# Statistics of the next batch in the last units of the output stage, its Fourier pieces in the first 48, its projection wholly beside the layer

## The chip, the cores and the metric

The kernel runs on one core of one Trainium2 chip. The metric is the device time of one execution in microseconds (us). TensorE is called PE in the profile, VectorE DVE, ScalarE ACT, GpSimd POOL; SyncE (SP) issues most of the DMAs and ACT the rest. The core has 16 DMA engines.

## The reference

Input `x` is 4 batches of 256 channels of 256x256 pixels in float32. Two layers follow one another; cut to what matters:

```python
# layer 0: a radial/angular gain on the spectrum of 16 mixed channels
xp  = einsum('bchw,mc->bmhw', x, w_in)             # 256 -> 16 channels
fs  = fftshift(fft2(xp, norm='ortho'))
enh = (abs(fs) + EPS) * gain * exp(1j * angle(fs))
x1  = x + einsum('bmhw,cm->bchw', ifft2(ifftshift(enh)).real, w_out)
# layer 1
mu, var = mean(x1, axis=(1, 2, 3)), var(x1, axis=(1, 2, 3))   # one pair per batch
y = (x1 - mu) * rsqrt(var + EPS) * gn_w + gn_b
y = 2x2 mean pool of y;  y, gate = einsum(w_in, y)             # 128x128 pixels
y = silu(depthwise 3x3 conv(y))
y = 0.5 * (bidirectional scan over rows + over columns) * sigmoid(gate)
out = x1 + bilinear_resize(einsum(w_out, y))                   # back to 256x256
```

The mean and the variance of a batch need the finished Fourier result of that batch, and nothing of layer 1 can start before them.

## The kernel before

Each engine has a queue written out by hand, and the engines meet only by semaphores. The work of a batch `b` falls into these parts:

- **A**, projection: 64 *halves* (1 MB of `x` each, in a ring of `SLOTS` = 6 buffers). A half is squared and summed on ACT (`square`), pooled 2x2 on DVE (`pool_rows`, `pool_cols`), and every second half TensorE projects the pair to 2x16 channels (`project`); `proj_d` and `pool_d` keep the results in HBM.
- **B**, Fourier: `PIECES` = 76 pieces, of which 64 hold TensorE work: for each of 16 channels `fwd1`, `fwd2`, `inv1`, `inv2` (eight 128x256 passes each), with copies out of PSUM on ACT (`after_piece`) and the gain on DVE for two channels at a time (`shape_gain`). `fwd1` and `inv1` write PSUM bank 6, `fwd2` and `inv2` bank 7. The order of pieces is fwd1, inv1, fwd2, inv2 (of an older channel), and so on. The result goes to `xe_d`.
- **Statistics**: 8 steps. Each loads 0.5 MB of `xe_d` and 0.5 MB of `proj_d` (SP, `load_stats`), multiplies by two small matrices (PE, `gram`, `twice`), and pools and sums on DVE. After the last step come the sums (`tot_in`), the mean and variance in some twenty tiny DVE instructions, and the pooled result split into three bfloat16 parts (`part_a`, `part_b`, `part_c`), which SP stores to `ps_d` in six DMAs of 0.5 MB (`ps_out`). The layer reads them back as `st`, and PE and POOL wait for that.
- **Layer**: 71 steps on 128x128 pixels: conv and scans of rows in the first 36, scans of columns and the gate in the rest. Each column step loads 0.5 MB of `pool_d`.
- **E**, output: 64 units; a unit loads 1 MB of `x`, PE computes 2x4 banks (`wup`, `wxe`), DVE adds, ACT stores 1 MB of `out`. ACT also loads `sum_d`, `gate_d` and `xe_d`.

The order of stages is A(0), B(0), then for each batch D(b) and E(b), with a barrier of all engines between stages (`phase`). D is the statistics followed by the layer of batch b. Work of the next batch (`other`) is woven in: its halves into D, its Fourier pieces into E:

```python
def halves_in_stats(it):
    return [it]
TAIL = (8, 9, 10, 11)
def halves_in_layer(s):
    if s < 32:
        return [12 + s]
    return range(44 + 20 * (s - 32) // 36, 44 + 20 * (s - 31) // 36) if s < 68 else []
def pieces_of(i):
    return range(PIECES * i // 64, PIECES * (i + 1) // 64)
```

So 12 halves of the next batch lie beside the statistics (8 in the steps, 4 in `TAIL`), 32 in the first 32 layer steps, 20 in the 36 steps after. In E, ACT issues the store of unit i-1 (which waits for DVE's adds) ahead of the copies of the pieces of unit i. The last batch has no `other`.

Of the kernel before, what the change touches and what calls it, by code (L numbers as in the profile page):

```python
# [32 lines left out]
CM = 16  # L33
# [144 lines left out]
def build(nc, B, x, out, t):  # L178
    ctx = ExitStack()
    with ctx:  # L180
# [162 lines left out]
        def _(sp):  # L343
# [71 lines left out]

            for k, (kind, b, other) in enumerate(order):
# [5 lines left out]
                if kind == "B":  # L422
                    start_fourier(b)
                    for i in range(PIECES):
                        around_piece(b, i)
                if kind == "D":
                    for q in range(2):
                        sp.wait_ge(s[f"xe_out{q}"], 128 * (b + 1))
                        sp.wait_ge(s[f"proj_out{q}"], 256 * (b + 1))
                        sp.wait_ge(s[f"pool_out{q}"], 256 * (b + 1))  # L430

                    def load_stats(it):
                        if it >= 2:
                            sp.wait_ge(s["st_done"], 8 * b + it - 1)
                        for dst, src in ((xe_t[it % 2], xe_d[b]), (xq_t[it % 2], proj_d[b, CM:2 * CM])):
                            sp.dma_start(dst, src.rearrange("m (g n) -> g m n", g=8)[:, :, it * 1024:(it + 1) * 1024])\
                              .then_inc(s[f"st_in{it % 2}"], 16)
                    load_stats(0)
                    load_stats(1)
                    for it in range(8):  # L440
                        if other is not None:
                            for a in halves_in_stats(it):
                                half_step(other, a)
                        if it + 2 < 8:
                            load_stats(it + 2)
# [17 lines left out]
                    if other is not None:  # L463
                        for a in TAIL[:2]:
                            half_step(other, a)
                    for n, (sem, src) in enumerate((("part_a", 0), ("part_a", 0), ("part_a", 0), ("part_b", 1), ("part_b", 1), ("part_c", 2))):
                        i = (0, 3, 5, 1, 4, 2)[n]
# [832 lines left out]
```

## Time and profile before

| | us |
|---|---|
| median of three runs | 4925.38 (4918.55 to 4936.22) |
| the profiled execution | 4918.13 |
| its span | 4916.2 |
| PE busy | 3885.6 (79% of the span) |
| DVE busy | 3328.5 (68%) |
| ACT busy | 1676.6 (34%) |
| DMA, mean over the span | 266 GB/s |

The kernel is a row of stages with different limits, so the busy shares of the whole say little. The stage borders are read in the trace from the first instructions after each barrier: D(0) begins at 562.3 us, E(0) near 1197, D(1) at 1697.8, D(2) at 2825.7, D(3) at 3957.6, E(3) near 4450. "DMA" in a table of stretches is the mean busy share of the 16 DMA engines, PEclk the granted TensorE clock as a share of full speed.

### The profile page before, as it was taken

The page shows a single profiled execution, that of the slowest core. Times are in us where ns is not written, and L with a number is a line of the kernel's source. Part 1 is how long each engine was busy: PE and PEld are TensorE (multiplying, and loading weights), DVE is VectorE, ACT ScalarE, POOL GpSimd, SP SyncE. Part 2 cuts the span into 40 slices and gives each one's busy share as a digit, 9 for nine tenths or more (in the row PEclk, how much of TensorE's full clock was granted, in tenths as well). Part 3 has the DMA queues.
Part 4 walks back from the last instruction along what each step waited for, and adds up shares of the span by engine and source line. Part 5 has one row for each costly group of instructions (what it writes and reads, how often), then busy time and mean ns, then how long its engine had stood idle before and what let it go on. Part 6 is the DMA issues. An engine that isn't in the chain of part 4 may idle for free.

```text
span 4916.2 us, 40015 instructions
## 1 busy us (share of the span) xinstructions
PE 3885.6 (79%) x12884; PEld 1690.6 (34%) x12884; DVE 3328.5 (68%) x4760; ACT 1676.6 (34%) x2310; POOL 407.4 (8%) x428
## 2 busy tenths in 40 slices
PE   3336659987989749987889848999788949997777
PEld 2004414422444314432444313433344414432222
DVE  2344448887767638888777646889767726897665
ACT  1453236675111026667011025668111103472000
POOL 0000000001211000000212100000211100002221
PEclk9568879998999879999999979999898979999888
DMA  5883377777989877778888967778888853357888
GB/s 168 317 317 114 102 245 259 256 262 273 343 316 330 301 229 274 259 255 305 306 326 328 334 209 265 263 245 305 300 321 328 322 191 100 107 188 270 336 337 339
DMA packets 361453, 1308.74 MB, mean 266 GB/s; under 512 B 36646, under 2 KB 71462, under 8 KB 295710
## 3 DMA queue, kind: packets, MB, share of 16 engines
q1 hardware_dynamic: 226078, 869.92, 51.8%
q10 hardware_dynamic: 135168, 436.26, 23.7%
q8 instruction: 106, 1.74, 0.1%
q14 instruction: 101, 0.83, 0.0%
HBM read 840.47 MB, written 465.58 MB: 266 GB/s over the span
## 4 chain that ended last, share of the span: by engine, by line
PE 51%; DMA 14%; DVE 11%; issue 8%; ACT 5%; ACTq 1%; POOL 1%; SPq 0%; DVEq 0%; POOLq 0%
PE bank L688 11%; PE bank L656 11%; PE bank L621 7%; DMA Y<-proj_d 5%; DMA Z<-gate_d 5%; PE bank L691 4%; PE bank L639 3%; PE bank L642 3%; DVE ring L1256 3%; PE bank L545 2%; PE bank L577 2%; PE bank L585 2%; DMA Z<-pool_d 2%; PE bank L567 2%; PE bank L558 2%
## 5 line engine op out<-in xcount | busy, mean ns | idle before, releaser
L688 PE MATMUL bank<-Z,wup 128*128 128x512 f32 x2048 | 997.1, 629 | 153.2 <-DVE ring L1256 63.3
L1256 DVE TENSOR_TENSOR ring<-ring,bank 128x1024 f32<-128x1024 f32 x512 | 601.6, 1216 | 391.2 <-PE bank L691 380.1
L621 PE MATMUL bank<-Z,wpool 128*128 128x512 f32 x1024 | 501.6, 613 | 155.8 <-issue 104.3
L688 PEld LDWEIGHTS bank<-Z,wup 128*128 128x128 f32 x2048 | 398.2, 200 | 646.5 <-issue 500.8
L656 PE MATMUL bank<-Y,taps 128*128 128x512 f32 x1280 | 570.9, 592 | 4.3 <-ACT Y L833 4.3
L710 ACT ACTIVATE Z<-ring 128x2048 bf16<-128x2048 f32 x256 | 488.2, 1907 | 216.4 <-ACT Z L717 79.0
L545 PE MATMUL bank<-ring,wproj 128*32 128x512 f32 x2048 | 307.5, 727 | 225.3 <-DMA ring<-in_x 164.4
L986 DVE TENSOR_TENSOR Z<-ring 128x1024 f32<-128x1024 f32 x256 | 312.2, 1220 | 242.8 <-DMA ring<-in_x 240.5
L908 POOL TENSOR_TENSOR Y<-Y,Z 128x512 f32<-128x512 f32 x128 | 163.3, 1276 | 3204.7 <-DMA Z<-gate_d 3204.6
L621 PEld LDWEIGHTS bank<-Z,wpool 128*128 128x128 f32 x1024 | 194.1, 193 | 456.4 <-issue 377.8
L656 PEld LDWEIGHTS bank<-Y,taps 128*128 128x128 f32 x1280 | 240.5, 188 | 315.2 <-issue 307.3
L639 PE MATMUL bank<-Y,wscan 128*128 128x512 f32 x512 | 310.4, 688 | 16.0 <-ACT Y L830 16.0
L1183 DVE TENSOR_TENSOR_SCAN Z<-Z 128x516 f32<-128x516 f32 x256 | 311.9, 1218 | 0.0
L1176 DVE TENSOR_TENSOR_SCAN Z<-Z 128x516 f32<-128x516 f32 x256 | 309.3, 1208 | 0.0
L642 PE MATMUL bank<-Y,wscan 128*128 128x512 f32 x512 | 300.3, 668 | 1.8 <-DVE Z L1171 1.8
L691 PE MATMUL bank<-Z,wxe 32*128 32x512 f32 x2048 | 300.2, 657 | 0.0
L1164 DVE SCALAR_TENSOR_TENSOR Z<-Y,vec,Z 128x512 f32<-128x512 f32 x384 | 286.7, 747 | 3.0
L607 PE MATMUL bank<-Y,gram 128*128 128x512 f32 x128 | 94.6, 831 | 210.2 <-DMA Y<-proj_d 210.2
L833 ACT ACTIVATE Y<-bank,stat 128x512 f32<-128x512 f32 x128 | 99.7, 779 | 430.0 <-PE bank L623 430.0
L816 ACT ACTIVATE Z<-bank,vec 128x512 f32<-128x512 f32 x256 | 176.1, 688 | 198.5 <-PE bank L639 122.8
L1164 DVE SCALAR_TENSOR_TENSOR Z<-Y,vec,bank 128x512 f32<-128x512 f32 x128 | 95.6, 747 | 210.1 <-PE bank L656 210.1
L1171 DVE SCALAR_TENSOR_TENSOR Z<-bank,vec,Z 128x512 f32<-128x512 f32 x256 | 190.0, 742 | 66.5 <-ACT Z L819 64.9
(162 smaller groups left out, 4387.5 us busy)
## 6 DMA issues: line engine op xcount, KB each, us to landing
ring<-in_x SPq DMA_DIRECT2D x512, 1024.0 KB, 8.6
out<-ring ACTq DMA_DIRECT2D x256, 1024.0 KB, 10.7
Z<-pool_d SPq DMA_DIRECT2D x256, 512.0 KB, 4.8
pool_d<-Z SPq DMA_DIRECT2D x128, 512.0 KB, 4.1
proj_d<-Z ACTq DMA_DIRECT2D x128, 256.0 KB
sum_d<-Z SPq DMA_DIRECT2D x128, 256.0 KB, 4.3
gate_d<-Z ACTq DMA_DIRECT2D x128, 256.0 KB, 4.6
Z<-sum_d ACTq DMA_DIRECT2D x128, 256.0 KB, 5.5
```

Of the source, the lines that this page charges most:

```text
L545: last = mm(bank[32 * k:32 * k + 32, 7, :], wproj[:, h, :], src[k // 2][:, a:a + 512], start=h == 0, stop=h == 1)
L621: mm(dst, wpool[:, h, o * P:(o + 1) * P], pl[j % 2][:, h, :], start=h == 0, stop=False)
L639: mm(bank[:, 2 + q, :], wscan[:, 2 * col, :], rhs, start=True, stop=True).then_inc(s["z_ps"], 1)
L642: mm(bank[:, 4 + q, :], wscan[:, 2 * col + 1, :], rhs, start=True, stop=True).then_inc(s["v_ps"], 1)
L656: last = mm(bank[:, i % 2, :], taps[:, n, :], rhs, start=n == 0, stop=n == len(TE_TAPS) - 1)
L688: mm(bank[:, 2 * pair[e] + m, :], wup[:, h * P:(h + 1) * P], up[p % 2][:, a:a + 512], start=True, stop=False)
L691: last = mm(bank[:, 2 * pair[r // 2] + r % 2, :], wxe[g32, p % 2, h * P:(h + 1) * P], xe_c[p // 2 % 2][g32, :], start=False, stop=True)
L710: A(junk, src, ACT.Square, accum_out=sum_xx[b % 2][:, a:a + 1]).then_inc(s["square_done"], 1)
L986: tt(vr, xr[:, :, 0, :], xr[:, :, 1, :], ALU.add).then_inc(s["ve_pool"], 1)
L1164: stt(rows4(conv[i % 2]), src, dw[:, tap:tap + 1], rows4(acc), ALU.mult, ALU.add).then_inc(s["ve_conv"], 1)
L1183: v.tensor_tensor_scan(out=fsc[q][:, 0:SCAN], data0=keep[q][:, 0:SCAN], data1=take[q][:, 0:SCAN], initial=0.0, op0=ALU.mult, op1=ALU.add)
L1256: tt(xv, xv, bank[:, 2 * pair:2 * pair + 2, :].rearrange("p k n -> p (k n)"), ALU.add).then_inc(s["added"], 1)
```

## The change

The statistics of batch b leave D(b). For batch 0 they stand at the end of B(0), with nothing woven in. For the later ones they stand in E(b-1): the first two loads in unit 49 of SP's queue, one step in each of units 51 to 58, the sums in unit 59, the variance and the parts in units 61 and 62, and the six stores of the parts after the last unit. The statistics now use PSUM banks 6 and 7 in every step (before, four banks in turn), so a step's matmuls wait for the DVE work of the step before. The Fourier pieces, before spread over 64 units, go into the first 48. D is the layer alone; all 64 halves of the next batch lie beside it: 32 in the first 32 steps, and 32 instead of 20 in the 36 steps after.

```diff
-def halves_in_stats(it):
-    return [it]
-TAIL = (8, 9, 10, 11)
 def halves_in_layer(s):
     if s < 32:
-        return [12 + s]
-    return range(44 + 20 * (s - 32) // 36, 44 + 20 * (s - 31) // 36) if s < 68 else []
+        return [s]
+    return range(32 + 32 * (s - 32) // 36, 32 + 32 * (s - 31) // 36) if s < 68 else []
 def pieces_of(i):
-    return range(PIECES * i // 64, PIECES * (i + 1) // 64)
+    return range(PIECES * i // 48, PIECES * (i + 1) // 48) if i < 48 else ()
+FIRST_STAT = 51
+def stat_of(i):
+    return [i - FIRST_STAT] if 0 <= i - FIRST_STAT < 8 else []
...
 # SP, stage D: the waits for xe_out and proj_out, load_stats and the ps_d stores go
-                    load_stats(0)
-                    load_stats(1)
-                    for it in range(8):
...
 # SP, stage E
+                            if i == FIRST_STAT - 2:
+                                start_stats(other)
+                                load_stats(other, 0)
+                                load_stats(other, 1)
+                            for it in stat_of(i - 1):
+                                if it + 2 < 8:
+                                    load_stats(other, it + 2)
                         load_upto(use_of["E", b, i] + SLOTS - 2)
                     if other is not None:
+                        store_parts(other)
...
 # PE, stage E
                             for m in pieces_of(i):
                                 fourier(other, m)
+                            for it in stat_of(i):
+                                gram_step(other, it)
+                            if i == FIRST_STAT + 10:
+                                total(other)
...
+            def gram_step(b, it):
+                q = it % 2
+                pe.wait_ge(s[f"st_in{q}"], 32 * (4 * b + it // 2 + 1))
+                if it:
+                    pe.wait_ge(s["st_done"], 8 * b + it)
...
 # ACT, stage E: split_a in unit 60, split_b in unit 62
 # DVE, stage E: the step ahead of the adds of its unit
+                        if other is not None:
+                            for it in stat_of(i):
+                                stat_step(other, it)
                         xs = x_ready(dve, "E", b, i)
                         dve.wait_ge(s["up_ps"], u + 1)
...
+                            if i == FIRST_STAT + 8:
+                                stat_sums(other)
+                            if i == FIRST_STAT + 10:
+                                stat_variance(other)
+                            if i == FIRST_STAT + 11:
+                                stat_norm(other)
```

PE's queue in the output stage E(0), around the Fourier pieces of the middle units. A unit is one `wup` row and one `wxe` row; a `fwd` or `inv` row is a piece. Before:

```order
L688 MATMUL bank<-Z,wup 128x512 x4
L691 MATMUL bank<-Z,wxe 128x512 x4
L558 MATMUL bank<-fwd,Z 128x256 x4
L688 MATMUL bank<-Z,wup 128x512 x4
L691 MATMUL bank<-Z,wxe 128x512 x4
L577 MATMUL bank<-inv,Z 128x256 x4
L688 MATMUL bank<-Z,wup 128x512 x4
L691 MATMUL bank<-Z,wxe 128x512 x4
```

and now, in PE's queue at the same channels:

```order
L694 MATMUL bank<-Z,wup 128x512 x4
L697 MATMUL bank<-Z,wxe 128x512 x4
L558 MATMUL bank<-fwd,Z 128x256 x4
L577 MATMUL bank<-inv,Z 128x256 x4
L694 MATMUL bank<-Z,wup 128x512 x4
L697 MATMUL bank<-Z,wxe 128x512 x4
L567 MATMUL bank<-fwd,Z 128x256 x4
L694 MATMUL bank<-Z,wup 128x512 x4
```

More units hold two pieces, and here the two write the same PSUM bank: over the stage there are 8 units with two working pieces before (4 of them in the same bank) and 19 now (9 in the same bank).

SP's queue, the end of E(0) and the begin of D(1). L380 is a load of `x` for E, L376 one for a half, L436 (now L426) a load for the statistics. Before:

```order
L380 DMA ring<-in_x 128x2048 x21
L376 DMA ring<-in_x 128x2x1024 x4
L436 DMA Y<-xe_d 128x1x1024
L436 DMA Y<-proj_d 128x1x1024
L436 DMA Y<-xe_d 128x1x1024
L436 DMA Y<-proj_d 128x1x1024
L376 DMA ring<-in_x 128x2x1024
L436 DMA Y<-xe_d 128x1x1024
L436 DMA Y<-proj_d 128x1x1024
```

and now, in SP's queue, from the last two steps' loads to the begin of the layer:

```order
L426 DMA Y<-xe_d 128x1x1024
L426 DMA Y<-proj_d 128x1x1024
L380 DMA ring<-in_x 128x2048 x3
L376 DMA ring<-in_x 128x2x1024 x4
L432 DMA ps_d<-Y 8x16x2048 x6
L455 DMA Z<-pool_d 128x1024 x2
L461 DMA Z<-ps_d 96x2048 x2
L376 DMA ring<-in_x 128x2x1024
```

The loads of the statistics now stand between the loads of `x` of the output stage, and the six stores of the parts stand last in it, behind every load.

## Rows read from the trace of the kernel before

**Rows 1.** Stretches: us, busy us of each engine (instructions), clock, DMA share, GB/s.

```profile
core 0: us, PE busy (x) PEld busy (x) DVE busy (x) ACT busy (x) POOL busy (x), PEclk, DMA share, GB/s
562.30:702.10 139.80, 55.45 (x162) 19.43 (x163) 50.40 (x102) 33.22 (x35) 1.04 (x8) 0.71 0.66 201
...
1197.00:1697.80 500.80, 434.88 (x1536) 219.86 (x1536) 362.78 (x544) 52.83 (x89) 96.91 (x98) 0.94 0.89 324
1240.00:1690.00 450.00, 404.03 (x1440) 205.40 (x1442) 335.57 (x519) 51.63 (x87) 80.24 (x79) 0.95 0.90 331
1697.80:1835.00 137.20, 53.52 (x162) 18.75 (x162) 50.30 (x102) 33.21 (x35) 1.07 (x8) 0.70 0.66 205
2825.70:2965.00 139.30, 52.86 (x162) 18.59 (x162) 50.29 (x102) 33.22 (x35) 1.07 (x8) 0.70 0.67 203
3957.60:4056.00 98.40, 38.02 (x67) 15.23 (x67) 25.55 (x60) 3.92 (x3) 1.04 (x8) 0.71 0.47 143
```

**Rows 2.** Timeline around the parts' stores in D(0) and D(3), and E(0)'s last adds.

```profile
669.63 7.83 SPq L469 DMA_DIRECT2D ps_d<-Y  x6
...
702.11 3.61 PE L621 MATMUL bank<-Z,wpool 128*128 128x512 f32 x4 [28.10 <-issue]
...
4032.31 10.35 SPq L469 DMA_DIRECT2D ps_d<-Y  x6
...
4055.99 3.75 PE L621 MATMUL bank<-Z,wpool 128*128 128x512 f32 x4 [20.88 <-issue]
...
1691.12 2.35 DVE L1256 TENSOR_TENSOR ring<-ring,bank 128x1024 f32<-128x1024 f32 x2 [4.08 <-PE bank L691]
```

**Rows 3.** DMA while the parts are stored, 4032 to 4056 us, in 40 slices.

```profile
DMA  0025554634545555554555554454553200588997
GB/s 0 0 68 96 55 109 82 137 109 191 191 178 218 212 198 218 212 212 198 212 212 212 218 212 205 205 212 205 218 212 123 102 14 0 75 130 314 328 225 184
```

**Rows 4.** Groups of DVE's adds, 1240 to 1690 (E(0)) and 4480 to 4900 (E(3)).

```profile
L1256 DVE TENSOR_TENSOR ring<-ring,bank 128x1024 f32<-128x1024 f32 x118 | 138.6, 1216 | 108.5 <-PE bank L691 108.4
...
L1256 DVE TENSOR_TENSOR ring<-ring,bank 128x1024 f32<-128x1024 f32 x124 | 145.7, 1216 | 30.0 <-PE bank L691 24.3 <-DMA ring<-in_x 4.5
```

**Rows 5.** PE's timeline in E(0): units, pieces and two pieces in one unit.

```profile
1359.27 1.99 PE L558 MATMUL bank<-fwd,Z 128*128 128x256 f32 x8
1365.23 3.75 PE L577 MATMUL bank<-inv,Z 128*128 128x256 f32 x8 [3.96 <-issue]
...
1449.64 3.60 PE L577 MATMUL bank<-inv,Z 128*128 128x256 f32 x8 [7.98 <-issue]
...
1459.51 3.60 PE L688 MATMUL bank<-Z,wup 128*128 128x512 f32 x8
...
1464.11 1.99 PE L585 MATMUL bank<-inv,Z 128*128 128x256 f32 x8
1465.94 3.60 PE L688 MATMUL bank<-Z,wup 128*128 128x512 f32 x8
```

**Rows 6.** The page's group of the statistics' first matrix, 32 steps.

```profile
L607 PE MATMUL bank<-Y,gram 128*128 128x512 f32 x128 | 94.6, 831 | 210.2 <-DMA Y<-proj_d 210.2
```

**Rows 7.** Forward scans (one a layer step): scan 27 and the last, D(0) and D(3).

```profile
978.67 1.23 DVE L1183 TENSOR_TENSOR_SCAN Z<-Z 128x516 f32<-128x516 f32 x1
...
L1183 DVE TENSOR_TENSOR_SCAN Z<-Z x64: 1197/1225/1231, 738.3 to 1185.5; 128x516 f32<-128x516 f32 x64
...
4302.99 1.22 DVE L1183 TENSOR_TENSOR_SCAN Z<-Z 128x516 f32<-128x516 f32 x1
...
L1183 DVE TENSOR_TENSOR_SCAN Z<-Z x64: 1199/1224/1230, 4087.7 to 4459.5; 128x516 f32<-128x516 f32 x64
```

**Rows 8.** Groups of one half's pooling on DVE and its DMA rates, 1040 to 1160.

```profile
L986 DVE TENSOR_TENSOR Z<-ring 128x1024 f32<-128x1024 f32 x12 | 14.6, 1215 | 0.0
L995 DVE SCALAR_TENSOR_TENSOR Z<-Z 128x512 f32<-128x512 f32 x12 | 8.3, 694 | 1.2 <-DVE Z L986 0.5
...
DMA packets 11635, 36.50 MB, mean 304 GB/s; under 512 B 1093, under 2 KB 1093, under 8 KB 11500
```

More of the change, by code:

```diff
@@ L425, in _ @@
                         around_piece(b, i)
+                    start_stats(b)
+                    for it in range(8):
+                        load_stats(b, it)
+                    store_parts(b)
                 if kind == "D":
                     for q in range(2):
-                        sp.wait_ge(s[f"xe_out{q}"], 128 * (b + 1))
-                        sp.wait_ge(s[f"proj_out{q}"], 256 * (b + 1))
                         sp.wait_ge(s[f"pool_out{q}"], 256 * (b + 1))
[L432 to L437, printed above, removed]
-                    load_stats(0)
-                    load_stats(1)
-                    for it in range(8):
[L441 to L445, printed above, removed]
                     def load_pooled(j):
@@ L462, in _ @@
                     load_pooled(1)
[L463 to L467, printed above, removed]
-                        sp.wait_ge(s[sem], b + 1)
-                        sp.dma_start(ps_d[b, i].rearrange("m (g n) -> g m n", g=8), part[src]).then_inc(s["ps_out"], 16)
                     sp.wait_ge(s["ps_out"], 96 * (b + 1))
@@ L472, in _ @@
                     load_stack(1)
-                    if other is not None:
-                        for a in TAIL[2:]:
-                            half_step(other, a)
                     for step in range(STEPS):
@@ L595, in _ @@
                         fourier(b, n)
+                    for it in range(8):
+                        gram_step(b, it)
+                    total(b)
                 if kind == "D":
@@ new lines, in stat_variance @@
+            def stat_variance(b):
+                dve.wait_ge(s["part_a"], b + 1)
+                tt(res, pe_t, part[0], ALU.subtract).then_inc(s["res_a"], 1)
+                dve.wait_ge(s["tot_ps"], b + 1)
+                ts(stat[:, 2:4], bank[:, 6, 0:2], 1.0 / (SIDE * PIX), None, ALU.mult)
+                dve.drain()
+                tt(stat[:, 6:7], stat[:, 2:3], stat[:, 2:3], ALU.mult)
+                dve.drain()
+                tt(stat[:, 4:5], stat[:, 3:4], stat[:, 6:7], ALU.subtract)
+                dve.drain()
+                ts(stat[:, 4:5], stat[:, 4:5], 0.0, GN_EPS, ALU.max, ALU.add)
+                dve.drain().then_inc(s["var_set"], 1)
@@ L1154, in conv_tap @@
+                    for it in range(8):
+                        stat_step(b, it)
+                    stat_sums(b)
+                    stat_variance(b)
+                    stat_norm(b)
+                if kind == "D":
                     def conv_tap(i, m):
```

200 lines of the change are left out of this document (88 added, 112 removed).

## The prediction

> **What bounds the kernel now.** I read first the table of stretches, because the stages differ. In D's part ahead of the layer (the statistics) nothing is near its limit: of D(0)'s 139.8 us PE is busy 55, DVE 50, and the DMAs move 201 GB/s; D(1) and D(2) read the same, D(3), with no next batch, 98.4 us at 143 GB/s [rows 1]. That is latency: load, multiply, sum, store, load again. The output stage is the opposite. E(0) takes 500.8 us with PE busy 435, and from 1240 to 1690 the DMA engines are 0.90 busy at 331 GB/s while PE is busy 404 of 450 [rows 1]. PE and DMA are both close. Counting DVE's adds (two a unit) gives the pace: 118 adds, 59 units in 450 us, 7.63 us a unit; in E(3), without pieces, 62 units in 420 us, 6.8 us [rows 4].
>
> Last I read the timelines. The six stores of the parts are issued at 669.63 and the first matmul of the layer starts at 702.11, 32.5 us later; in D(3) 23.7 us (4032.31 to 4055.99) [rows 2]. This tail is a chain of its own: while the stores run, the DMA share is 5 tenths, at 205 to 218 GB/s [rows 3]. So half of the engines work.
>
> **Part 1: the statistics leave D.** For batch 0 they run at the end of B(0) alone, just as D(3) runs them alone now. I take D(3)'s 98.4 for D(0)'s 139.8: 41 us saved.
> For the others the steps vanish from the path, but not the stores. SP comes to them after the last loads, which wait for the store of unit 61, so about with the last adds. Between 23.7 and 32.5 us pass then to the first matmul. Today the stage border itself lies 1697.8 - 1693.5 = 4.3 us after the last add (1691.12 + 2.35) [rows 1, 2]. So the gap inside the sum is 19 to 28 us; I take 24. Saved: 137.3 - 24 = 113 in D(1), 139.3 - 24 = 115 in D(2), 98.4 - 24 = 74 in D(3) [rows 1]. Together with batch 0: 343 us.
>
> **Part 2: twelve halves more beside the columns of the layer,** three times. The 32 row steps keep one half each, so they cost nothing new. From scan 27 to the last scan D(0) takes 206.8 us with 20 halves, D(3) 156.5 with none: 2.5 us a half, 30 us for twelve [rows 7]. Least is DVE's own work, 1.215 + 0.694 and a short read, 2.0 us, 24 us together. Most is that the DMAs bind: a half moves 1.05 MB in and 0.39 MB out (its shapes), twelve 17.3 MB, which at the 304 GB/s of this phase is 57 us [rows 8]. I take 35, since the rate is already near that of E. Three times 35 = 105 us.
>
> **Part 3: the front of E, 48 units.** A unit and a piece take PE 1465.94 - 1459.51 = 6.43 us, the piece 1465.94 - 1464.11 = 1.83 of it, the unit 4.6 [rows 5]. 64 working pieces in 48 units make 4.6 + 1.33 x 1.83 = 7.05 us a unit of pure PE work, 0.6 more than now. Today the pace of 7.63 leaves 1.2 us over 6.43. If all of the 1.2 is slack, units stay at 7.6: +0. If all is handoffs (PE waits for ACT's copy, ACT for DVE's adds), it stays and grows with the pieces: 7.05 + 1.6 = 8.65, +49 us. What speaks for handoffs: two pieces of one bank in a unit cost 4.0 and 8.0 us of wait, and the matmuls after them run at half pace (3.75 for 1.99) [rows 5]; there are 9 such units now instead of 4. I take 8.1: 48 x 0.47 = +22 us.
> [...]
>
> **Part 4: the tail of E, 16 units.** Eight carry no piece and no step: E(3)'s 6.8 us instead of 7.63, -7 us. Eight carry a step of 1.05 MB. Plain units move 2.43 MB (2.1 of x and out, the rest gating), 357 GB/s at 6.8 us. If the step's loads go over half of the engines as the parts' stores do [rows 3], those engines need 6.8 us for their half of the unit and 1.05 / 0.21 = 5.0 for the step: 11.8 us, against 7.63 now: +33 us. PE needs less: a step's four passes on the first matrix take 94.6 / 32 = 2.96 us at the clock of that stage [rows 6], the second as many, with the unit 10.5 us. DVE's 2.5 us hide. Sums, variance and splits of 2.3 us each delay adds by about 4 us. Tail: -7 + 33 + 4 = +30 us.
> The half of the engines is what the row shows (5 tenths). The Trainium skill, "DMA: Bandwidth & Descriptors", Why a DMA increments its semaphore by 16 and not by 1, gives the reason: a DMA is spread over the largest number up to 16 that divides its outermost dimension, here 8. The trace agrees. Were it spread over all, a step unit would take (2.43 + 1.05) / 0.357 = 9.7 us, and the sum would be 50 us lower.
> E together: 22 + 30 = +52 us, three times 156.
>
> **Sum.** -343 + 105 + 156 = -82 us. Against the profiled execution's own 4918.1 that is 4836. The median of the runs shown lies 7 us above it, so the median should come to 4843.
>
> **Rivals.**
> *The front holds its pace* (0.17). The 1.2 us is slack and the pieces fill it; E costs +30. For: in E(3), PE is not full, so DMA sets 6.8. Against: the waits of 4 and 8 us stand in PE's own queue. Time: 4843 - 66 = 4777.
> *Handoffs take the gain* (0.15). The front goes at 8.65 us a unit, E costs +79: the sum is -343 + 105 + 237 = -1, time 4924, no change.
> *The steps stand in line ahead of the adds* (0.15), the case on the other side. DVE's step stands ahead of the adds of its unit; if its load is late, adds, store of `out`, next load of x and next step all wait, and nothing overlaps. One load at D(3)'s 143 GB/s is 7.3 us, PE's step 5.9, DVE's 2.5, the unit's matmuls 4.6, the adds 2.4: 22.7 us at worst. It decides from 15.2 us a step unit on (then E costs +79). At 18 us E costs +102 and the time is 4993, slower. Against: loads are issued two units ahead, some 20 us, and x four ahead.
> *What the moved work gives it takes back at the border* (0.08). The parts' stores meet the last stores of `out`, the gap is 33 instead of 24 (+27 for three), and twelve halves cost 57 (+66): +11, time 4936.
> The rest (0.45) is the forecast, with its own range of 4790 to 4895. That the statistics might stay on the path for another reason I don't see: all their inputs are there by unit 48.
>
> **How the numbers follow.** About 0.3% (15 us) is what a measurement of this kernel tells from no change. The forecast and the first rival are faster (0.62), and so are parts of the second and fourth where they come out milder: 0.72 in all. Within 0.3%: 0.12 from the same two. Slower: the third rival and the bad end of the others, 0.16. Range: all best ends (gap 19, halves 24, E +20) give -343 - 15 + 72 + 60 = -226, all worst (gap 35, halves 57, E +95) +146; leaving out a tenth on each side I take 4765 to 4945. It takes in the second and fourth rivals and not the third.
>
> **What the profile after would show.** Part 1: the first matmul of the layer 24 to 30 us after the last add of E; D(0) reached some 98 us after the last piece. Part 2: scan 27 to the last near 240 us. Part 3: adds of the first 48 units 8.1 us apart, and waits at `inv1` and `inv2` in units with two pieces. Part 4: step units near 12 us with the DMA share at 9 tenths. I am wrong if step units take over 15 us, if the front goes at 7.6, or if the gap at the border is far from 24 us.

## The result, and the profile after

The changed kernel takes 5043.76 us (median of four runs, 5034.06 to 5059.77), the kernel before 4923.68 beside it: a ratio of 1.0242, 95% interval 1.0211 to 1.0273. It is 2.4% slower. Forecast were 4843 us and a range up to 4945; the time lies outside it, on the other side.

The profiled execution has a span of 5050.3 us, 134 more than before. To find them I cut both traces at the same events of PE's queue: a unit of E begins with its first `wxe` matmul, a layer with its first `wpool` matmul (both us from the span's start).

| stretch (us) | before, batches 0 / 1 / 2 | after | sum of the differences | forecast |
|---|---|---|---|---|
| statistics: last Fourier piece of B(0), or last unit of E, to the layer, four times | 144.8 / 145.3 / 149.4 / 103.9 | 109.7 / 34.1 / 32.8 / 33.1 | -334 | -343 |
| layer, with 12 halves more | 514.0 / 512.7 / 512.7 | 551.2 / 552.7 / 549.9 | +114 | +105 |
| E, all 64 units | 473.7 / 468.2 / 474.0 | 590.8 / 585.6 / 587.6 | +348 | +156 |
| of it the first 48 units | 368.6 / 363.6 / 370.1 | 431.7 / 428.7 / 432.3 | +190 | +66 |
| units 50 to 57, since the change eight steps | 63.6 / 63.0 / 62.4 | 125.0 / 122.7 / 121.2 | +180 | +99 |

(The last E, without a next batch, and the smaller stretches make up the rest.) Of the 216 us between the forecast (-82) and the result (+134), 192 lie in one row, E: +348 for +156. Per batch it costs 116 us and not 52, 63 of them in the front and 60 in the step units, with some 7 us gained in the units without either.

The border did nearly what was forecast. The first group is the timeline of the end of E(0) and the begin of D(1) after the change (start, duration, engine, line, operation, tiles, idle time before and what ended it); it answers to [rows 2]:

```profile
1811.36 9.94 SPq L432 DMA_DIRECT2D ps_d<-Y  x6
...
1813.78 2.35 DVE L1258 TENSOR_TENSOR ring<-ring,bank 128x1024 f32<-128x1024 f32 x2 [0.19 <-issue]
...
1839.61 0.80 SPq L461 DMA_DIRECT2D Z<-ps_d  x2
...
1844.76 2.04 PE L623 MATMUL bank<-Z,wpool 128*128 128x512 f32 x2 [32.99 <-DMA Z<-ps_d]
```

From the end of the last adds (1813.78 + 2.35 = 1816.1) to the first matmul of the layer pass 28.6 us; 24 was taken, and 28 was the upper end. The scans answer to [rows 7]: scan 27 of D(0) begins at 945.11, the last at 1185.3.

```profile
945.11 1.23 DVE L1182 TENSOR_TENSOR_SCAN Z<-Z 128x516 f32<-128x516 f32 x1
...
L1182 DVE TENSOR_TENSOR_SCAN Z<-Z x64: 1190/1224/1227, 704.7 to 1185.3; 128x516 f32<-128x516 f32 x64
```

That is 240.2 us for the column part, where "near 240" was forecast. The layer of batch 0 starts 109.7 us after the last piece (first row of the table), where some 98 was named.

Now E. The stretches after the change, in the columns of [rows 1]: the front of E(0) (48 units), its eight step units, the front of E(1) and its step units.

```profile
core 0: us, PE busy (x) PEld busy (x) DVE busy (x) ACT busy (x) POOL busy (x), PEclk, DMA share, GB/s
1219.80:1651.50 431.70, 363.75 (x1273) 195.05 (x1272) 289.81 (x483) 51.97 (x88) 70.15 (x74) 0.91 0.77 277
1660.90:1785.90 125.00, 76.10 (x195) 30.23 (x195) 52.56 (x74) 0.00 (x0) 11.43 (x13) 0.81 0.73 244
...
2397.40:2826.10 428.70, 360.16 (x1273) 193.09 (x1272) 287.25 (x482) 51.97 (x88) 69.09 (x74) 0.92 0.76 279
...
2835.50:2958.30 122.80, 76.20 (x196) 30.04 (x196) 52.59 (x74) 0.00 (x0) 11.40 (x13) 0.79 0.76 256
```

and the same two places of E(0) in the kernel before:

```profile
core 0: us, PE busy (x) PEld busy (x) DVE busy (x) ACT busy (x) POOL busy (x), PEclk, DMA share, GB/s
1216.10:1584.70 368.60, 329.50 (x1179) 169.29 (x1178) 276.77 (x422) 42.46 (x71) 75.55 (x74) 0.95 0.89 326
1597.60:1661.20 63.60, 54.13 (x189) 25.82 (x188) 50.86 (x79) 5.87 (x10) 9.66 (x10) 0.95 0.88 323
```

In the front the DMA share falls from 0.89 to 0.77 and PE's busy share from 0.89 to 0.84: both engines that were close to their limits in the same 48 units are now further from them, so the front is slower because engines wait for one another, not because one is full. The waits stand where the forecast looked for them: in E(1)'s front PE is idle for 67 us ahead of `inv1` and `inv2`, before 34. In the step units of E(0) and E(1) the share is 0.73 to 0.76 at 244 to 256 GB/s, against 0.88 and 323 before; 9 tenths were forecast. The waits of E(0)'s step units (engine, line, waited for: us in total, times, longest):

```profile
POOL Y L910 <- DMA Z<-gate_d: 75.2, 4, 25.8
...
PE bank L599 <- DMA Y<-proj_d: 48.9, 8, 17.9
DVE Y L1082 <- DMA Y<-proj_d: 22.3, 3, 14.2
```

and those of SP's queue in the same units:

```profile
SPq L380 <- DMA out<-ring: 91.7, 9, 23.5
SPq L426 <- DVE Y L1088: 25.8, 3, 11.9
```

PE stands 49 of 125 us before `gram_step`, waiting for the step's load, and its idle clock falls with it (0.81). The longest of these waits, in the timeline:

```profile
1693.15 0.75 SPq L426 DMA_DIRECT2D Y<-proj_d  x1
...
1709.71 0.69 DVE L1082 TENSOR_TENSOR Y<-Y 128x512 f32<-128x512 f32 x1 [14.15 <-DMA Y<-proj_d]
1709.73 2.08 PE L599 MATMUL bank<-Y,gram 128*128 128x512 f32 x2 [17.88 <-DMA Y<-proj_d]
...
1717.41 0.33 SPq L380 DMA_DIRECT2D ring<-in_x  x1
...
1720.15 2.35 DVE L1258 TENSOR_TENSOR ring<-ring,bank 128x1024 f32<-128x1024 f32 x2 [3.37 <-PE bank L697]
```

The adds before these ended at 1694.3, the next begin at 1720.15: in one late load the unit took 28.2 us. The load was issued at 1693.15, after PE had come to it: the lead that it has by the code is lost in SP's queue, where it stands behind loads of `x`, and these wait for a store of `out` to land (91.7 us in these eight units, 58.9 before). From 1693.9 to 1717.41 SP issues nothing, since its next load of `x` waits for such a store, issued by 1694.7. The eight units of E(0) take 17.6, 12.2, 28.2, 10.5, 19.9, 9.3, 17.6 and 9.7 us.

### The profile page after: what moved, and what is told of

Its sections match the earlier page's. It is cut to its first block, busy times and chain, and to the rows that moved or that the text cites. A ratio compares the mean times of both kernels' runs of the same rounds, so it can differ in the third digit from the quotient of the medians.

```text
span 5050.3 us, 40045 instructions
## 1 busy us (share of the span) xinstructions
PE 3929.9 (78%) x12884; PEld 1712.4 (34%) x12884; DVE 3315.8 (66%) x4760; ACT 1672.4 (33%) x2310; POOL 386.2 (8%) x428
## 4 chain that ended last, share of the span: by engine, by line
PE 50%; DMA 20%; DVE 10%; issue 5%; ACT 3%; ACTq 2%; POOL 1%; SPq 1%; DVEq 0%; POOLq 0%
PE bank L658 11%; PE bank L694 11%; PE bank L623 7%; DMA Z<-gate_d 5%; DMA Z<-pool_d 4%; DMA Y<-proj_d 4%; PE bank L697 3%; PE bank L641 3%; PE bank L644 3%; PE bank L585 3%; DMA out<-ring 2%; PE bank L577 2%; DVE ring L1258 2%; PE bank L545 2%; PE bank L567 2%
## 5 line engine op out<-in xcount | busy, mean ns | idle before, releaser
L623 PE MATMUL bank<-Z,wpool 128*128 128x512 f32 x1024 | 528.7, 642 | 226.6 <-DMA Z<-ps_d 119.0
L1229 DVE SCALAR_TENSOR_TENSOR Z<-Y 128x520 f32<-128x520 f32 x128 | 95.0, 742 | 240.7 <-POOL Y L914 240.7
L585 PE MATMUL bank<-inv,Z 128*128 128x256 f32 x512 | 159.1, 465 | 118.6 <-issue 99.0
```

Source lines behind the costliest of these rows:

```text
L623: mm(dst, wpool[:, h, o * P:(o + 1) * P], pl[j % 2][:, h, :], start=h == 0, stop=False)
```

## The experiments

The trace names two dear places but not their causes. My account: both are local. The front is slow because two pieces stand in one unit (most of all two in the same bank) and each then waits for ACT and DVE; the step units are slow because the loads of the statistics go over half of the DMA engines. The rivals: that the costs come from the rest of the change (other halves, the new order of loads), that the front waits for the store which ACT issues ahead of its copies, and that the loads are merely issued too late (two steps ahead). Each expectation names what it weighs. Every kernel ran beside the kernel before on the same chip, whose medians were 4920.48 to 4927.57; the ratios refer to those.

### Each part of the change alone

Only the pieces in 48 units, all else as before:

```diff
-    return range(PIECES * i // 64, PIECES * (i + 1) // 64)
+    return range(PIECES * i // 48, PIECES * (i + 1) // 48) if i < 48 else ()
```

> The kernel before with one edit: the Fourier pieces in the first 48 units, all else as it was. In the changed kernel the first 48 units of E(0) take 431.7 us from the first wxe matmul to that of unit 48, before 368.6. Theory 1 (the front is a cost of its own, made by pieces alone): 428 to 435 us here too, the 15 units after it near 6.5 us each, so E some 530 us against 474, and the whole 150 to 180 us slower than before (5075 to 5105). Theory 2 (the front is slow in the changed kernel because of what the layer or the statistics leave behind, late transfers of the moved work): the front stays near 370 to 385 us and the whole is within 40 us of before.

Measured: 5086.29 us, one run (a second took 10060.91 us and is not used), 159 us more than the 4927.57 of before. The first 48 units take 432.2 / 432.8 / 432.3 us, the same as in the changed kernel. So the front's cost needs nothing else of the change. And what the emptied units at the end of E gave (49.5 us instead of some 63) was taken back by the statistics behind them, 158 / 160 / 116 us where before took 145 / 149 / 104. The traces show how. The first row is E(0)'s last 15 units (105.1 us before, 86.4 here), the second the statistics behind them in D(1). The kernel before:

```profile
DMA packets 7300, 35.12 MB, mean 334 GB/s; under 512 B 682, under 2 KB 1706, under 8 KB 3878
DMA packets 8490, 30.83 MB, mean 212 GB/s; under 512 B 562, under 2 KB 818, under 8 KB 8317
```

and with the pieces in 48 units:

```profile
DMA packets 5556, 31.30 MB, mean 362 GB/s; under 512 B 589, under 2 KB 589, under 8 KB 2182
DMA packets 9033, 34.50 MB, mean 218 GB/s; under 512 B 597, under 2 KB 597, under 8 KB 8664
```

At the end of E the DMAs run at 362 GB/s and still move 3.8 MB less there; 3.7 MB more land in the stage behind, whose first step starts 29.8 us after the last unit instead of 21.4. PE left E before its transfers were through. That is 8 of the 13 us; the rest comes in the steps.

Only the halves moved, all 64 into the layer, the statistics where they were:

```diff
 def halves_in_stats(it):
-    return [it]
-TAIL = (8, 9, 10, 11)
+    return []
+TAIL = ()
```

(and `halves_in_layer` as in the change)

> The kernel before with one edit: the statistics stay in D but carry no half of the next batch; all 64 lie beside the layer. The layer should cost 37 to 40 us more for each of three batches (what the changed kernel shows, first matmul of the layer to first unit: 514.0 to 551.2). The statistics without halves should take what D(3) shows, 98 us instead of 137 to 140. If the halves made the statistics slow (their x loads ahead of the statistics' loads in the queue), the two cancel: within 15 us of before. If the statistics take 137 us by themselves, the whole is 110 us slower.

Measured: 4917.56 us, ratio 0.9978 [0.9967, 0.999]. The layer takes 551.0 / 548.6 / 548.2 (+36 to +37 a batch), the statistics 106.1 / 108.0 / 105.5 (-39 and -41 in D(1) and D(2)). It cancels: a half costs the same 3 us wherever it lies. It also shows what lies between the 139 us of D(2) and the 98 of D(3) in [rows 1]: mostly halves in the queue of the statistics' loads.

### The DMA engines in the step units

A step's load is `m (g n) -> g m n` with g = 8: its outermost dimension has 8 entries. With the order of partitions turned round (channel outside, 16 entries) the same bytes land, each partition as another stretch; the small matrices follow.

```diff
-sp.dma_start(dst, src.rearrange("m (g n) -> g m n", g=8)[:, :, it * 1024:(it + 1) * 1024])
+sp.dma_start(dst, src.rearrange("m (g n) -> m g n", g=8)[:, :, it * 1024:(it + 1) * 1024])
...
-sp.dma_start(ps_d[b, i].rearrange("m (g n) -> g m n", g=8), part[src])
+sp.dma_start(ps_d[b, i].rearrange("m (g n) -> m g n", g=8), part[src])
...
-    block = (_np.arange(P)[:, None] // CM == _np.arange(P)[None, :] // CM)
+    block = (_np.arange(P)[:, None] % 8 == _np.arange(P)[None, :] % 8)
```

(plus a second weight tile whose columns are repeated 8 times instead of tiled)

> The changed kernel with another order of the statistics' partitions (partition = 8 x channel + stretch instead of 16 x stretch + channel), so that the outermost dimension of its loads and of the parts' stores is 16 instead of 8. Theory A (half of the 16 DMA engines carry these transfers and set their time): DMA share near 9 instead of 5 tenths while the parts are stored; a step's load lands in 10 to 13 us instead of 22, the eight statistics units of E take 80 to 95 us instead of 125, the gap from the last unit to the layer falls from 34 to 22 to 27 us, D(0) gains 20 us or more; the whole 130 to 180 us faster than the changed kernel (4870 to 4915). Theory B (8 engines are no limit; the transfers wait for HBM or for their place in the queue): within 30 us of the changed kernel.

And the rival, that the loads are issued too late: four buffers for the statistics instead of two, loads issued up to four steps ahead.

```diff
-xe_t = [yv(q * 1024, 1024) for q in range(2)]
+xe_t = [yv(a, 1024) for a in (0, 1024, 7168, 8192)]
...
+                            if 50 <= i < 56:
+                                load_stats(other, i - 48)
```

> The changed kernel with four buffers instead of two for the loads of the statistics, the loads issued from unit 49 on, four steps ahead; the transfers stay on half of the engines. The statistics units take 125 us for eight in the changed kernel and 89 with the partitions in the other order. If the half of the engines sets a rate (1.05 MB at 210 GB/s beside the unit's own traffic, 11.8 us a unit), they fall to 90 to 100 us. If it is the lead alone (a buffer comes free 22 us before its data is needed), they fall to 70 to 80 us, PE's own 8 to 9 us a unit. If neither, since the steps stand in line ahead of the adds, they stay above 115 us. Whole: 75 to 150 us faster than the changed kernel.

Measured: the other order 4883.55 us, ratio 0.9912 [0.9895, 0.9929]; four buffers 5015.1, ratio 1.0181 [1.0156, 1.0205]. The step units take 88.8 / 89.8 / 89.1 us with the order and 114.7 / 120.6 / 124.8 with the buffers, against 125.0 / 122.7 / 121.2. The order came out as expected; the buffers gave 29 us where 75 to 150 were expected, and most of that at the statistics of batch 0, so of the three cases named it comes nearest to the one in which the steps stand in line ahead of the adds. The DMA strips of E(1)'s step units (40 slices, tenths of all 16 engines busy), first of the changed kernel:

```profile
DMA  9995569748799995541399999855559986756698
...
DMA packets 6225, 31.45 MB, mean 256 GB/s; under 512 B 577, under 2 KB 577, under 8 KB 3639
```

then with the other order of partitions:

```profile
DMA  9999999879998999921589999999999759959798
...
DMA packets 6186, 30.92 MB, mean 344 GB/s; under 512 B 675, under 2 KB 675, under 8 KB 3592
```

The same bytes, but the runs of 5 are gone. In the longest wait above the share is 1.00 from 1700 to 1703 us, 0.54 from 1706 to 1709.7, where the step's load lands, and 0.50 from there to 1713, with a store of `out` on its way until 1717.4. That fits eight engines which carry the step's loads and are late with their part of everything else, while the other eight are done; engine by engine it is not shown. That the layout, and not the lead, is worth 32 to 36 us, the two kernels show. Of the 60 us that a batch's step units cost, 25 to 27 are left, and 8.39 MB more take 24 at 344 to 355 GB/s. The border gains as well, 26.9 / 25.1 / 24.3 instead of 34.1 / 32.8 / 33.1, and so do the statistics alone at the end of B(0), whose layer starts at 629.3 instead of 668.6. The front is as before this edit (429.0 / 432.2 / 432.4).

### The front: which neighbour costs

Nowhere two pieces of one bank in a unit; the table lets numbers 4g+1 and 4g+2 share a unit, 4g+3 and 4g+4 alternately:

```diff
-    return range(PIECES * i // 48, PIECES * (i + 1) // 48) if i < 48 else ()
+    return PIECE_UNITS[i] if i < len(PIECE_UNITS) else ()
```

> The changed kernel with the same 48 units of pieces, but no unit holds two pieces that write the same PSUM bank (pairs are inv1+fwd2 or inv2+fwd1). In the changed kernel the 9 such units take 7.4 us over their work, 66 us of the front's 90 us of excess. Theory 1 (the second piece waits for ACT's copy of the first, which stands behind the store that waits for DVE's adds of the unit before): the front falls from 432 to 375 to 395 us, the whole by 110 to 170 us, to 4875 to 4935. Theory 2 (DVE's gain is late since pieces come closer together, whatever the pairs): the waits move to other units, the front stays at 415 us or more and the whole gains less than 50 us.

Measured: 4943.62 us, ratio 1.0035 [1.0022, 1.0048]; front 397.8 / 396.5 / 396.6, 34 less, just short of the 375 to 395 of the first theory. About half of the 63 us, then, belongs to the nine such units.

ACT's copies ahead of its store, in units without a gain for ACT:

```diff
+                        late = other is not None and all(n % 8 >= 2 for n in pieces_of(i))
-                        if i:
+                        if i and not late:
                             store_out(b, i - 1)
...
+                        if i and late:
+                            store_out(b, i - 1)
```

> The changed kernel, but on ACT, in units whose pieces don't begin a group of the gain, the copies of a unit's pieces stand ahead of the store of the unit before, so they no longer wait for DVE's adds. The nine units with two pieces in one bank stay as they are. If the wait of the second piece goes over ACT's queue position (theory 1 in its full form), those units lose most of their 7.4 us each and the front falls from 432 to 375 to 395 us, as with the pairs apart. If the copy itself, or DVE's late adds, hold the piece back, the front stays above 415 us.

Measured: 5028.58 us, ratio 1.0203 [1.0168, 1.0238]; front 421.7 / 424.3 / 424.5, 4 to 10 less, so above 415 as in the second case. In the changed kernel `inv1` (L577) of a unit with `fwd1` indeed starts when ACT's copy is done, and that copy stands behind the adds. Timeline of the changed kernel, E(0):

```profile
1264.15 1.99 PE L558 MATMUL bank<-fwd,Z 128*128 128x256 f32 x8
...
1271.26 0.17 DVE L1064 COPY Z<-Z 128x8 f32<-128x8 f32 x1
...
1272.57 2.35 DVE L1258 TENSOR_TENSOR ring<-ring,bank 128x1024 f32<-128x1024 f32 x2
...
1275.40 0.60 ACT L747 ACTIVATE Z<-bank 128x512 f32<-128x512 f32 x1 [9.86 <-DVE ring L1258]
...
1276.10 3.75 PE L577 MATMUL bank<-inv,Z 128*128 128x256 f32 x8 [9.95 <-issue]
```

With the copies first, the same unit (unit 8, here of E(1), where the wait was 10.01 us) waits 3.90 us, and now for the gain on DVE. In unit 18 `inv1` waited for the gain in the changed kernel already, and goes on to. PE's timeline of E(1), unit 18 in the changed kernel:

```profile
2553.39 3.78 PE L577 MATMUL bank<-inv,Z 128*128 128x256 f32 x8 [7.11 <-DVE Z L1064]
```

and units 8 and 18 with the copies first:

```profile
2434.68 3.45 PE L577 MATMUL bank<-inv,Z 128*128 128x256 f32 x8 [3.90 <-DVE Z L1067]
...
2532.78 0.18 DVE L1067 COPY Z<-Z 128x8 f32<-128x8 f32 x1
2533.01 3.78 PE L577 MATMUL bank<-inv,Z 128*128 128x256 f32 x8 [7.33 <-DVE Z L1067]
```

`inv1` of the next pair of channels needs the gain that DVE is working on. So the copy's place in the queue was worth 6 us in one unit of nine, and the gain holds the piece back where the copy no longer does.

ACT's roots one piece later. ACT computes the roots of the gain (after `m_ready`, which DVE gives) ahead of the copy of piece number 2 of eight; the edit puts them behind it.

```diff
-                if g and r == 1 and g <= 8:
+                if g and r == 2 and g <= 8:
                     act.wait_ge(s["m_ready"], 8 * b + g)
```

> The changed kernel, but on ACT the wait for the gain's m_ready and the two reciprocal roots stand behind the copy of the next piece (number 2 of each eight) instead of ahead of it. In the changed kernel PE waits at two places of each group of eight pieces: at number 3 (inv2; units 12, 17, 22, 27, 32, 37, 42, some 7 us each) and at number 5 (inv1; units 8, 18, 23, 39). Theory G (number 3 waits because ACT holds the copy of number 2 back behind the root, which waits for DVE's adds and gain): those seven waits go, 30 to 50 us a stage, the front falls from 432 to 380 to 400 us, the waits at number 5 stay; the whole 90 to 150 us faster than the changed kernel. Theory P (the pair in one bank alone makes the wait): the units with pairs stay as they are, the front moves by less than 15 us.

Measured: 5004.59 us, ratio 1.0159 [1.014, 1.0178]; front 418.4 / 418.3 / 419.2, 10 to 13 less. That lies between the two theories (380 to 400, or less than 15 us of change). In E(0) PE's idle time ahead of number 3 falls from 35 to 20 us and that ahead of number 5 rises from 31 to 37: units 12, 17, 27 and 37 lose their wait, and unit 13 gets one of 7.3 us.

To see how much the gain itself does, two kernels leave most of it out on DVE (its stages are cut to five, two and one instruction, so the output lacks the spectral gain; PE, ACT and the DMAs have the work they had): once as the only edit, once with the pairs apart.

```diff
                 if stage == 2:
                     dve.wait_ge(s["root_ready"], n + 1)
-                    ...
+                    v.memset(small[0], 1.0).then_inc(s["ew_done"], 1)
```

> The changed kernel with most of the gain left out on VectorE (the output has no spectral gain): of each group's three stages, some 3, 2.7 and 6.7 us of small operations, 2.0, 0.8 and 0.1 us stay, with every semaphore as it was. Theory D (the front's waits are the gain's time on DVE's queue, reached through ACT's root or directly, once or twice per group of eight pieces): most of the 94 us of excess in the first 48 units goes, the front falls from 432 to 360 to 375 us. Theory P (two pieces in one bank in a unit wait for ACT's copy behind DVE's adds, gain or no gain): the nine units with pairs keep 2 to 4 us each, and the front stays at 375 us or more, the excess sitting in the pairs. If both were wrong (DMA holds the front), it stays above 410 us.

> The same with the pairs apart. Pure work of PE in the front is 338 us. Theory D: the pairs cost little without the gain, within 10 us of the run before. Theory P: 20 to 35 us less than the run before, 340 to 355 us. If DMA takes over as the bound, both end at the same 355 to 370 us with waits that are no longer at the pieces.

Measured: 4903.38, ratio 0.9966 [0.9953, 0.9979], front 388.4 / 395.1 / 388.6; with the pairs apart 4884.36, ratio 0.9931 [0.9908, 0.9953], front 381.7 / 381.2 / 383.9. The first front is above the 360 to 375 us of the first theory, where the second has 375 or more. With the gain gone the idle time ahead of number 5 falls from 31 to 10 and 12 us in E(0) and E(1), and units 13, 18 and 23, whose two pieces share a bank, are only 1.9 us over their work; unit 8 keeps 7 to 10. Putting the pairs apart now gives 5 to 14 us of the front instead of 34, so most of what the pairs cost, they cost for the gain between them. With the pairs apart six waits at number 3 stay (units 12 to 37; 4.5 to 5.7 us idle, and 6 to 8 with the slower matmuls behind), some 41 us a batch.

The third of that kind, with the roots later as well:

> The changed kernel with pairs apart, most of the gain left out on VectorE, and the root behind the copy of piece 2 on ACT. Without the gain seven waits of 6 to 7 us at piece 3 were left (44 us). If they come from the root's place in ACT's queue, they go: the front falls from 382 to 340 to 355 us, near PE's own 338. If the DMAs bind there (125 MB), it stays at 365 us or more.

Measured: 4816.12, ratio 0.978 [0.9742, 0.9817], front 359.9 / 357.2 / 361.1. The front was to end at 340 to 355 us if all the waits at number 3 came from the roots. Without the gain, 22 us of the front are the place of the roots in ACT's queue; with it, 10 to 13 were (the kernel with the roots alone).

### Everything together, and the version that moves nothing

Pairs apart, the other order of partitions and four buffers in one kernel; then this one with the roots later:

> The changed kernel with pairs apart, the other partition order and four buffers. If the causes add up: front 397 us, statistics units 68 to 80 us, gap to the layer 25 us, D(0) 39 us earlier than in the changed kernel: 5044 - 105 (pairs) - 39 (batch 0) - 3 x (50 + 8) = 4726, so 4705 to 4760, which is 3.5 to 4.5% faster than the kernel before. If the front then meets the statistics' early loads or DMA becomes the bound, 4780 or more.

> Pairs apart, the other partition order, four buffers, and the root behind the copy. With the pairs apart only the waits at number 3 were left (7 of about 7 us in units 12 to 42), so theory G expects the front near 345 to 365 us instead of 397, unless the DMAs, which need some 350 us for its 125 MB at 355 GB/s, bind first. Whole: 4768 - 3 x 40 = 4650 (4630 to 4690). Theory P: 4755 to 4770.

Measured: 4768.18, ratio 0.9676 [0.9653, 0.9699], and 4748.34, ratio 0.9633 [0.9613, 0.9653]. In the first of them the front takes 396.4 / 397.5 / 400.4, the step units 82.5 / 85.5 / 82.8 (68 to 80 was expected, and 4705 to 4760 for the whole). In the second the front takes 387.6 / 390.6 / 390.4; 345 to 365 was expected, and 4650 for the whole. The step units of E(1) in the first:

```profile
DMA  9999999999999999999999267899999999911176
...
DMA packets 6231, 30.38 MB, mean 355 GB/s; under 512 B 680, under 2 KB 680, under 8 KB 3803
```

At 3.80 MB a unit and 355 GB/s the units, 10.7 us each, now stand at the rate of the DMAs. In the front six waits of 5 to 6 us at number 3 are left. One of them, PE behind ACT behind DVE (timeline, E(1)):

```profile
2443.18 0.63 ACT L785 ACTIVATE Z<-Z 128x512 f32<-128x512 f32 x1 [6.16 <-DVE Z L1046]
...
2443.81 0.58 ACT L765 ACTIVATE Z<-bank 128x512 f32<-128x512 f32 x1
...
2444.49 3.75 PE L598 MATMUL bank<-inv,Z 128*128 128x256 f32 x8 [5.04 <-issue]
```

ACT's root (L785) waits for DVE, its copy (L765) stands behind, and `inv2` on PE behind the copy.

The other order of partitions on the kernel before, which moves no work at all:

> The kernel before with only the other partition order of the statistics, which stay in D. Their loads and the parts' stores then go over all 16 engines. From the changed kernel's pair of runs: the gap from the parts' stores to the layer 8 us shorter four times, the eight steps alone (batch 0) 31 us shorter; beside halves, whose own loads share the queue, 15 to 25 us shorter. Together 90 to 130 us: 4795 to 4840. It tells how much of the statistics' 140 us a stage was the half of the engines, without moving anything. If the stage is set by the halves' x loads ahead of them instead, less than 50 us.

Measured: 4747.48 us, ratio 0.9634 [0.9607, 0.9661], 3.7% faster than before, better than the 4795 to 4840 expected, and the fastest kernel of the study, level with the one above. The statistics take 100.2 / 100.8 / 71.1 us in D(1) to D(3) instead of 145.3 / 149.4 / 103.9. The whole move, with every mending, saves most of these 100 us and pays as much: against this kernel, the one with the three edits saves 73 to 76 us at the borders of D(1) and D(2), and pays 37 to 39 in the layer and 35 to 47 in E for each.

Two attempts to add the mendings of the front to it, the roots later, and that with the pieces spread so that no unit has two of a bank:

> The kernel before with the other partition order and the root behind the copy; the statistics stay in D, the pieces in all 64 units. There the excess over PE's own work was 45 to 60 us a stage, most of it at number 3. Theory G: E falls from 474 to 435 to 445 us, the whole from 4747 to 4630 to 4660. If the DMAs bind E without these waits (163 MB at 355 GB/s are 460 us), it stays above 4700.

> As the run before, and no unit with two pieces of one bank; the pieces take 57 units. Beside it, this prices the pairs where pieces are less dense: 4 such pairs in a stage with 1 to 6 us each. Up to 15 us a stage less, 40 us in all; or the same within 15 us, if the pairs cost only where the gain is close behind, or more, since three-piece stretches bring number 5 closer to the gain.

Measured: 4750.53, ratio 0.9635 [0.9619, 0.9652], and 4754.13, ratio 0.9647 [0.9632, 0.9661]. No gain. The first was expected at 4630 to 4660, or above 4700 if the DMAs bind E without these waits; its E takes 471.5 / 472.5 / 468.7. In the second E falls to 459.6 / 463.6 / 463.7, and the statistics behind it rise to 111.8 / 110.9 / 77.7. As with the pieces in 48 units, the end of E ran ahead of its transfers: 34.8 MB move in the statistics of D(1), 30.9 in the kernel without the two edits.

The last one asks what holds the mended front at 388 us when the short gain lets it go to 360: all mendings, and a table that keeps the pieces one further from the gain, (1,2), (3), (4), (5,6), (7,8).

> All three fixes and the root behind the copy, with another table of pieces: in each eight, units of (1, 2), (3), (4), (5, 6), (7, 8), so that three units lie between the gain's last stage (at 2) and the first piece that needs it (5), and no pair writes one bank. With the earlier table the front took 390 us and the whole 4748. If distance from the gain is what is left, the front takes 355 to 375 us and the whole 4640 to 4710. If the waits only move on again, 4735 to 4760.

Measured: 4749.23, ratio 0.9645 [0.9618, 0.9672], front 387.8 / 390.0 / 387.3. It gives nothing, so the distance of single pieces from the gain is not what is left. PE's waits in its front of E(1) say what is:

```profile
PE bank L705 <- DVE ring L1269: 34.7, 10, 6.1
PE bank L596 <- ACT Z L768: 2.5, 2, 1.2
```

L705 is `wup`, L1269 the adds. PE hardly waits at pieces any more; it waits for the adds of DVE at the units' own matmuls, in units 7 and 8 and then 13, 18 and on to 43, once a group of eight pieces, where DVE has the gain's last stage ahead of the adds. With the short gain and the roots later that wait is gone:

```profile
PE bank L598 <- ACT Z L770: 15.4, 3, 7.9
PE bank L707 <- DVE ring L1231: 2.0, 2, 1.1
```

## Why the prediction was wrong, step by step

**What bounds the kernel now.** The reading that PE and DMA are both close in E was right as a state and wrong as a guide: I took a unit's 1.2 us above PE's own work as a small reserve. PE's own work in units 1 to 48 (4.65 us a unit, 1.8 a piece) leaves 52 us for waits before and 94 after. The dear resource was neither engine, but the chain DVE gain, ACT copy or root, PE piece.

**Part 1, the statistics leave D: right.** 334 us saved, 343 forecast. The gap in the border of D(1) is 28.6 us, not 24, and batch 0 gave 35 by the first row of the table, not 41. The thought that batch 0 would go "just as D(3) runs them alone" held in kind, too.

**Part 2, the halves: right.** +114 for 105. That the 39 us which the halves cost in the statistics come back is the other face of it, shown by the kernel with the halves alone.

**Part 3, the front: the failing step, mis-sized** at 8.1 us a unit and +22. The trace has 9.0 us and +63; the bound above, +49, built from "all is handoffs, and grows with the pieces", was too low as well. I let a handoff grow by a third, from a mean; but a unit that got two pieces around the gain's turn waits until DVE is through with it: 10.0, 7.1 and 5.4 us in units 8, 18 and 23 of E(1). Some 21 of the 63 us are pieces' work (12 more at 1.8 us), 42 are waits: same-bank and gain-bound pairs 34 (pairs apart), the roots' place 7 to 22 (three ways of trying it). These overlap, and don't add. The waits of 4.0 and 8.0 us in [rows 5] were the right evidence; the number to multiply by them was not 4.6 + 1.33 x 1.83. The Trainium skill ("Perfetto Trace Analysis", Identifying the Most-Contended Engine) judges how near TensorE is to its limit by the busy share of the weight loads and not by that of the matmuls. In the front that share was 0.46 before and 0.45 after, and the front became 63 us longer: a low share says that PE was not full, and does not say that more work in a unit is free.

**Part 4, the tail: the second failing step, mis-sized** at 11.8 us a step unit and +33; measured are 15.6, 15.3 and 15.2 us, and +59 to +61. Half of the engines was read rightly from [rows 3], and the kernel with the other order shows it. Two sizes were off. The step units of E(1) move 31.45 MB / 8 = 3.93 MB, not 3.48, which alone makes (3.93 - 1.05) / 0.357 + 5.0 = 13.1 us. The surplus is the bill of the units ahead: units 42 to 49, which PE runs in 47.1 us, move 15.16 MB, 1.90 a unit where 2.43 belong to each. The rest, about 2.4 us, the sum had taken as overlap: SP issues a step's load only when a store of `out` has landed, and in the longest wait the DMA share stands near 5 tenths for 11 us. It was not measured by itself. The rule of the Trainium skill ("DMA: Bandwidth & Descriptors", Why a DMA increments its semaphore by 16 and not by 1), that a DMA is spread over the largest number up to 16 that divides its outermost dimension, is borne out, with 344 GB/s instead of 256 once that dimension is 16. The forecast that the sum "would be 50 us lower" with all engines was much too small: 160 us in that kernel. What I left out: the border (-7 to -9 each), the statistics after B(0) (-39), and the idle half.
The eight plain units, sums and splits among them, gave -7 a batch where -7 + 4 was forecast.

**The rivals.** *The steps stand in line ahead of the adds* was to decide from 15.2 us a unit on, and it reached 15.2 to 15.6; that is the one which came. By its own sum 15.4 us a unit make E cost +81, which would still be no change; the +116 need the front's +63 too, which I held in another rival (*handoffs take the gain*, at most +49). Both came together, and I had priced them one at a time. Against it I set that "loads are issued two units ahead"; in the trace that lead is used up before the loads are issued, and four buffers show that restoring it does not help much while the transfers go over half of the engines. The two had 0.30 of the chances, and their sum had none.

What stays open: with every mending the front takes 387 to 391 us, with the gain cut short as well 357 to 361. The waits name DVE's adds behind the gain for this, but no kernel with the whole gain avoids them. Nor is it known why the statistics in D(1) of the kernel with the pieces in 48 units lose 5 us more than their first step comes late.

## What to carry to other kernels

Before moving work off a path, look at how its transfers spread over the DMA engines: a share that stands at 5 tenths can be a layout, and turning it round gave 3.7% here without moving anything, as much as the move did with all its mendings, this one among them.

A mean pace says nothing about what packing costs where queues are in order. Find the operations that a queue serves in turn (here the gain on DVE, the root and the copy on ACT) and count the units in which two dependants now meet it.

Where a stage runs close to the rate of the DMAs, look at the bytes before emptying its last units: the matmuls can leave earlier, the transfers do not, and the stage behind pays.

Price local losses together: two rivals at 0.15 each of different places of the same stage are also one at their sum.

## What the runs showed of the hardware

The half-spread transfers ran at 205 to 218 GB/s [rows 3]; the same bytes with 16 entries outside at 344 to 355 GB/s together with the other traffic of a unit. Half-spread loads in a unit's line held the rate of all its traffic down: 31 MB at 256 GB/s, although only 1.05 of 3.93 MB a unit are theirs.

The granted clock followed PE's waits. Three stretches of the changed kernel, in the columns of [rows 1]: just after the longest wait, a unit's matmuls behind it, and the wait itself:

```profile
1709.70:1711.80 2.10, 2.07 (x3) 1.04 (x4) 1.13 (x3) 0.00 (x0) 0.00 (x0) 0.50 0.50 185
1715.30:1718.90 3.60, 3.60 (x13) 1.36 (x11) 1.23 (x2) 0.00 (x0) 1.13 (x2) 1.00 0.41 127
1697.00:1709.60 12.60, 0.00 (x0) 0.00 (x0) 0.00 (x0) 0.00 (x0) 0.00 (x0) 0.50 0.84 314
```

In the 12.6 us without work the clock is 0.50, its lower level, and still 0.50 in the step's first matmuls, a pair of which takes 2.08 us (1709.73); at 1715.3 it is 1.00 again. Over the step units it is 0.81 where it was 0.95 before, so a wait costs PE more than its length.
